# A graph layer's product moved ahead of its sum and kept by nodes, inside the loop that builds the adjacency matrix

**Trace summary.** One profiled execution on the slowest core, in us unless ns is written; L12 is line 12 of the kernel. 1 busy time (PEld: TensorE's weight loads), 2 busy tenths in 40 slices (PEclk: granted clock), 3 DMA queues, 4 the chain that ended last, 5 costly groups with the idle time before them and its releaser, 6 DMA issues.

```text
span 359.1 us, 7718 instructions
## 1 busy us (share of the span) xinstructions
PE 308.9 (86%) x2802; PEld 239.5 (67%) x2802; DVE 223.1 (62%) x545; ACT 151.3 (42%) x347; POOL 57.8 (16%) x111
## 2 busy tenths in 40 slices
PE   0854889998999999999999749969999899999840
PEld 0423888787989989888998734546666646666630
DVE  3667847779487779877883189552444454444583
ACT  1233343756547656665666466522222221111421
POOL 6602310512302110331010121201111000000001
PEclk9998558898589999999999867998999999999995
DMA  4560221332322533343332000000000000000022
GB/s 109 130 171 15 76 90 51 97 117 72 106 59 91 148 107 101 91 148 99 109 100 64 2 1 1 2 0 0 2 0 3 0 0 2 0 0 2 0 50 47
DMA packets 24562, 20.32 MB, mean 57 GB/s; under 512 B 9488, under 2 KB 23601, under 8 KB 24524
## 3 DMA queue, kind: packets, MB, share of 16 engines
q1 hardware_dynamic: 18544, 14.77, 14.8%
q0 software_dynamic: 1856, 3.80, 3.5%
q10 hardware_dynamic: 4124, 1.24, 1.5%
HBM read 18.78 MB, written 1.01 MB: 55 GB/s over the span
## 4 chain that ended last, share of the span: by engine, by line
PE 69%; DVE 17%; issue 4%; DMA 3%; ACT 3%; POOL 1%; PEld 0%; DVEq 0%; SPq 0%; PEldq 0%; ACTq 0%
PE PS L1214 19%; PE PS L1203 12%; PE PS L1294 11%; PE PS L1221 9%; PE PS L1343 5%; PE PS L1347 4%; DMA big<-in_dst,big 2%; PE PS L1358 2%; PE PS L1332 2%; DVE work L751 2%; PE PS L1236 1%; DVE rdeg L686 1%; DVE work L737 1%; ACT work L1112 1%; DMA big<-in_dst 1%
## 5 line engine op out<-in xcount | busy, mean ns | idle before, releaser
L1000 ACT ACTIVATE big<-PS 128x500 f16<-128x500 f32 (+2 forms) x163 | 83.5, 573 | 69.1 <-PE PS L1203 68.6
L686 DVE TENSOR_TENSOR rdeg<-work 128x1008 bf16<-128x1008 bf16 (+1 forms) x127 | 81.3, 686 | 37.6 <-PE PS L1203 36.6
L1294 PE MATMUL PS<-big,work 125*128 125x500 f16 (+1 forms) x350 | 70.9, 356 | 0.0
L1214 PE MATMUL PS<-work 128*64 128x25 f32 x1000 | 69.3, 226 | 0.0
L1214 PEld LDWEIGHTS PS<-work 128*64 128x64 f32 x1000 | 66.7, 149 | 2.8 <-issue 0.6
L1294 PEld LDWEIGHTS PS<-big,work 125*128 125x128 f16 x350 | 32.3, 97 | 33.0 <-issue 1.9
L1221 PE MATMUL PS<-big,work 125*128 125x250 f16 (+1 forms) x325 | 43.0, 290 | 1.3 <-DVEq L617 1.3
L1203 PE MATMUL PS<-rdeg 128*128 128x125 bf16 x401 | 35.3, 233 | 6.1 <-DVE rdeg L686 5.1
L811 DVE TENSOR_TENSOR work<-work,PS 125x256 f32<-125x256 f32 (+1 forms) x14 | 5.5, 392 | 52.1 <-ACT work L1112 51.9
L1221 PEld LDWEIGHTS PS<-big,work 125*128 125x128 f16 x325 | 32.7, 107 | 6.1 <-DVEq L617 1.7
L1203 PEld LDWEIGHTS PS<-rdeg 128*128 128x128 bf16 x401 | 26.6, 105 | 14.8 <-DVE rdeg L686 8.4
(11 more groups left out here) (192 smaller groups left out, 308.9 us busy)
## 6 DMA issues: line engine op xcount, KB each, us to landing
work<-in_edge_attr SPq DMA_DIRECT2D x101, 128.0 KB, 2.2
work<-in_edge_attr POOLq DMA_DIRECT2D x24, 128.0 KB, 2.9
X<-in_x ACTq DMA_DIRECT2D x1, 781.2 KB
out<-work SPq DMA_DIRECT2D x1, 500.0 KB
out<-work SPq DMA_DIRECT2D x1, 250.0 KB
big<-in_dst SPq DMA_DIRECT2D x1, 207.5 KB
big<-in_src SPq DMA_DIRECT2D x1, 207.5 KB
key_scratch<-big ACTq DMA_DIRECT2D x1, 207.5 KB
```

Source lines behind the costliest of these rows:

```text
L686: v.tensor_tensor(two[:, 0:m, 0:KW].rearrange("p g (k t) -> p g k t", t=2), codes[:, bass.ds(it * SG + first, m), :].unsqueeze(2).to_broad ...
L1000: act.activation(a3_unit(it, u, n), bank(UBANK[u % 5], n * P).rearrange("p (g s d) -> p s g d", g=n, d=GD), ACT.Copy).then_inc(unit_free, 1)
L1214: ins = mm(PS[H:128, 5, s * SD:(s + 1) * SD], ering[:, s, c, :], one_e[:, s, c, :], start=(c == 0), stop=(c == SC - 1))
L1294: ins = mm(bank(S % 2, w), parts[S // NT][0:P, s, :], a3_tile(t, s)[0:P], start=(s == 0), stop=(s == NB - 1))
```

**Old kernel.**

| what | value |
|---|---|
| time, median of 3 | 359.83 us |
| profiled execution, its own time | 360.86 us |
| span of the profile | 359.1 us |
| TensorE busy | 308.9 us (86%) |
| VectorE busy | 223.1 us (62%) |
| ScalarE busy | 151.3 us (42%) |
| GpSimd busy | 57.8 us (16%) |
| last build product ends (chain, 198.70 + 2.16) | 200.9 us |
| clock granted to TensorE, whole span | 0.907 |

**Reference program.**

```python
h = x @ W0.T
s = segment_sum(h[src], dst); cnt = segment_sum(1, dst)
x = layernorm(x + s / max(cnt, 1))            # first layer
h = x
for t in range(2):                            # two rounds
    a = concat([h[dst], h[src], e], 1) @ W_msg[t] + b_msg[t]
    act = segment_sum(a, dst) / max(deg, 1)
    h = gru_cell(act, h, W_ih[t], W_hh[t], b_ih[t], b_hh[t])
return layernorm(x + h)
```

**Patch.** The node features are transposed and multiplied by the first layer's weights in the first step (`x_tiles`, `y_tiles`), split into a high and a low f16 part (`y_high`, `y_rest`), and a column of ones is kept beside them. The sum over a block (`gcn_block`) takes the adjacency block as weights and yields nodes by features with the degree as the 129th column, in two sets of 25 products. VectorE takes it over two steps later, with division, residual and moments (`gcn_take`, `gcn_scale`), and ScalarE normalizes (`gcn_std`, `gcn_norm`). The transposes back, `gcn_dense`, `degrees`, the dummy products of `keep_clock` and the passes over all blocks behind the loop go. Edge features begin behind the third batch of a step, with the two sets of sums among the products that follow. All window positions are counted before the first codes; the key computation moves into the first step; SyncE's edge loads wait for the first gathered windows. The bias additions move from GpSimd to TensorE, and the split of the bias to VectorE in steps 7 and 8; the input checks are laid over more steps.

```diff
             sp.wait_ge(estart_ready, 1)
+            sp.wait_ge(kwin0_in, 2 * 16)
             load_windows(0, 0, SS_SP, False)
+            sp.wait_ge(key_ready, 1)
+            sp.dma_start(key_dram.rearrange("(p c) -> p c", c=EC), key[0:P, :]).then_inc(key_out, 16)
             with sp.Fori(1, ITS) as it:
...
-            dve.wait_ge(consts, 10)
+            dve.wait_ge(consts, 9)
             count(0)
             pointers(0, 1)
             count(1)
             pointers(5, 6)
+            for n in range(2, 6):
+                count(n)
+            pointers(1, 5)
             dve.wait_ge(est_t, 1)
             v.tensor_copy(estart_i[0:1, :], bank(0)[0:1, 0:NS]).then_inc(estart_ready, 1)
 
...
+            def y_rest(t):
+
+                blks = blocks_of(t)
+                n, sl = len(blks), slice(blks[0], blks[-1] + 1)
+                y = bank(4, n * 2 * H, P).rearrange("p (b f) -> p b f", b=n)
+                dve.wait_ge(yhi_ready, t + 1)
+                v.scalar_tensor_tensor(yparts[0:P, sl, H:2 * H], yparts[0:P, sl, 0:H], -LO, y[:, :, H:2 * H],
+                                       ALU.mult, ALU.add).then_inc(y_split, 1)
+
+            def gcn_take(i):
+
+                n = 2 if i < ITS else 1
+                sl = slice(2 * i, 2 * i + n)
+                S = bank(7, n * YW, P).rearrange("p (b f) -> p b f", b=n)
+                dve.wait_ge(gsum_ready, i + 1)
+                ch.add(v.tensor_scalar(rnode[0:P, sl], S[:, :, 2 * H], 1.0, None, ALU.max))
+                ch.done(v.tensor_scalar(gsum[0:P, 0:n, :], S[:, :, H:2 * H], 1.0 / LO, None, ALU.mult))
+                ch.add(v.reciprocal(rnode[0:P, sl], rnode[0:P, sl]))
+                v.tensor_tensor(gsum[0:P, 0:n, :], gsum[0:P, 0:n, :], S[:, :, 0:H], ALU.add).then_inc(gcn_done, 1)
+                dve.wait_ge(gcn_done, i + 1)
+                ch.wait()
+                for k in range(n):
+                    b = 2 * i + k
+                    ch.add(v.scalar_tensor_tensor(X0[0:P, b, :], gsum[0:P, k, :], rnode[0:P, b:b + 1], X0[0:P, b, :],
+                                                  ALU.mult, ALU.add))
+                ch.wait()
+                for k in range(n):
+                    ch.add(v.bn_stats(gst[0:P, k, :], X0[0:P, 2 * i + k, :]))
+                ch.wait()
+                for k in range(n):
+                    ch.add(v.bn_aggr(mv[0:P, 2 * i + k, :], gst[0:P, k, :]))
+                ch.wait()
+                dve.sem_inc(gvar_ready, 1)
+
+            def gcn_scale(i):
+
+                n = 2 if i < ITS else 1
+                sl = slice(2 * i, 2 * i + n)
+                dve.wait_ge(gstd_ready, i + 1)
+                ch.done(v.reciprocal(rstd[0:P, sl], rstd[0:P, sl]))
+                ch.done(v.scalar_tensor_tensor(nmean[0:P, sl], mv[0:P, sl, 0], -1.0, rstd[0:P, sl], ALU.mult, ALU.mult))
+                dve.sem_inc(normed, 1)
+
...
+                if at == (0, 3):
+                    y_rest(0)
+                if at == (0, 4):
+                    y_rest(1)
+                if at == (0, 5):
+                    y_rest(2)
+                    y_rest(3)
+                if at == (1, 0):
+                    y_rest(4)
+                if at == (1, 1):
+                    y_rest(5)
+                    y_rest(6)
...
+                if it >= 2 and i == 2:
+                    gcn_take(it - 2)
+                if it >= 2 and i == 5:
+                    gcn_scale(it - 2)
...
             def one_es(it, ns):
-                dve.wait_ge(esum_ready, it + 1)
+                if it:
+                    dve.wait_ge(e_used, it * SS)
...
+            gcn_take(ITS - 1)
+            gcn_scale(ITS - 1)
 
             def usual():
-                dve.wait_ge(gcn_used, ITS)
-                v.reciprocal(rnode[0:P, 0:NB - 1], rnode[0:P, 0:NB - 1]).then_inc(rn_ready, 1)
-                dve.wait_ge(rn_ready, 1)
-                split_rn(slice(0, NB - 1))
                 dve.wait_ge(unit_ready, UCREDIT + SU * ITS + LU)
-                dve.wait_ge(esum_ready, ITS + 2)
-                gcn_stats(0)
-                gcn_stats(1)
+                dve.wait_ge(e_used, EDGE_STEPS)
                 for t in range(NT):
-                    sl = slice(blocks_of(t)[0], blocks_of(t)[-1] + 1)
-                    dve.wait_ge(gstd_ready, t + 1)
-                    ch.done(v.reciprocal(rstd[0:P, sl], rstd[0:P, sl]))
-                    normalize(X0, blocks_of(t))
-                    dve.sem_inc(normed, 1)
+                    gcn_rest(t)
+                    if t == 0:
+                        gcn_take(ITS)
+                    if t == 1:
+                        gcn_scale(ITS)
+                        split_rn(slice(0, NB))
                     if t == 3:
-                        dve.wait_ge(gcn_used, ITS + 1)
-                        v.reciprocal(rnode[0:P, NB - 1:NB], rnode[0:P, NB - 1:NB]).then_inc(rn_ready, 1)
-                        dve.wait_ge(rn_ready, 2)
-                        split_rn(slice(NB - 1, NB))
-                    if t + 2 < NT:
-                        gcn_stats(t + 2)
-                    if t >= 1:
-                        gcn_rest(t - 1)
-                    if t == 4:
                         spread(0)
-                gcn_rest(NT - 1)
...
+            def x_back(t):
+
+                w = len(blocks_of(t)) * P
+                act.wait_ge(xt_ready, t + 1)
+                act.activation(HE[0:H, TILE * t:TILE * t + w], bank(7, w, H), ACT.Copy).then_inc(xt_copied, 1)
+
+            def y_high(t):
+
+                blks = blocks_of(t)
+                n, sl = len(blks), slice(blks[0], blks[-1] + 1)
+                act.wait_ge(yps_ready, t + 1)
+                act.activation(yparts[0:P, sl, 0:H], bank(4, n * 2 * H, P).rearrange("p (b f) -> p b f", b=n)[:, :, 0:H],
+                               ACT.Copy).then_inc(yhi_ready, 1)
+
+            def gcn_std(i):
+
+                sl = slice(2 * i, min(2 * i + 2, NB))
+                act.wait_ge(gvar_ready, i + 1)
+                act.activation(rstd[0:P, sl], mv[0:P, sl, 1], ACT.Sqrt, bias=eps_col[0:P, 0:1]).then_inc(gstd_ready, 1)
+
+            def gcn_norm(i):
+
+                act.wait_ge(normed, i + 1)
+                for b in range(2 * i, min(2 * i + 2, NB)):
+                    ins = act.activation(X0[0:P, b, :], X0[0:P, b, :], ACT.Identity, bias=nmean[0:P, b:b + 1],
+                                         scale=rstd[0:P, b:b + 1])
+                ins.then_inc(h0_ready, 1)
 
...
+                if it >= 2 and u == 6:
+                    gcn_std(it - 2)
+                if it >= 2 and u == (11 if it < ITS else 6):
+                    gcn_norm(it - 2)
...
+                    if it == 1 and u == 1:
+                        y_high(6)
+                    if it == 0 and u in (1, 3, 5, 7, 9):
+                        k = u // 2
+                        if k >= 1:
+                            y_high(k - 1 if u < 9 else 4)
+                        x_back(k if u < 9 else 5)
+                        if u == 7:
+                            y_high(3)
+                            x_back(4)
+                    if it == 0 and u == 9:
+                        y_high(5)
+                        x_back(6)
...
-                    act.wait_ge(esum_ready, ITS + 2)
-                    scale(0)
-                    scale(1)
-                    std(0, gvar_ready, gstd_ready)
-                    scale(2)
-                    std(1, gvar_ready, gstd_ready)
+                    act.wait_ge(unit_ready, UCREDIT + SU * ITS + LU)
                     for t in range(NT):
-                        if t + 3 < NT:
-                            scale(t + 3)
                         sl = slice(blocks_of(t)[0], blocks_of(t)[-1] + 1)
-                        act.wait_ge(normed, t + 1)
                         a.activation(parts[0][0:P, sl, 0:H], X0[0:P, sl, :], ACT.Copy).then_inc(h_ready, 1)
-                        if t == 0:
-                            gcn_sums(ITS, 1)
-                        if t + 2 < NT:
-                            std(t + 2, gvar_ready, gstd_ready)
-                        if t == 0:
-                            gcn_out(ITS, 1)
                         if t >= 1:
                             hand_over(0, t - 1, gen)
-                        if t == 5:
+                        if t == 1:
+                            gcn_std(ITS)
+                        if t == 3:
+                            gcn_norm(ITS)
+                        if t == 4:
                             spread(0)
...
+            def x_tiles(t):
+
+                pe.wait_ge(x_in, 16)
+                if t:
+                    pe.wait_ge(xt_copied, t)
+                for i, b in enumerate(blocks_of(t)):
+                    ins = nc.tensor.transpose(bank(7, 512, H)[:, i * P:(i + 1) * P], X0[0:P, b, :], ident[0:P, 0:P])
+                ins.then_inc(xt_ready, 1)
+
+            def y_tiles(t):
+
+                pe.wait_ge(xt_copied, t + 1)
+                if t:
+                    pe.wait_ge(y_split, t)
```

(192 more changed lines are left out.)

165 lines of the change are left out of this document (57 added, 108 removed).

**Predicted.** The prediction took TensorE to bound the settled loop before and VectorE after, with steps no shorter. Its terms summed as 359.8 + 3 - 3 + 2 - 2 - 5 = 355 us, range 344 to 363.

**Outcome.** New time over old: 1.0712, so slower.

The changed kernel took 386.4 us in the median of 4 runs (384.07 to 395.52), the kernel before 359.96 us. The ratio is 1.0712, with a 95% interval of 1.0618 to 1.0806. The profiled execution after took 395.52 us, some 11 us more than the two quickest; from 163 to 205 us in it the clock granted to TensorE was 0.59 in the mean.

What follows compares the result with a forecast made beforehand.

Steps and rivals of the forecast that it cites:

- The first step: First step: 25 transposes and 25 f32 products replace the dummy matmuls, partly at the low clock; +2 us.
- The start: Before the loop: edge loads wait for the gather of the first windows, whose 7.99 us should shorten; -3 us.
- A step: Settled loop: TensorE needs about 10.7 us, VectorE 12.2 us and becomes the limit; about +0.3 us on 11 steps, +3.
- The prediction's rival: Loop: VectorE's waits make a step 13 us, TensorE idles and falls to low clock; 366 us; chance of slower 0.23.
- Checks spread: Loop: input checks spread over more steps; -2 us.
- Behind the loop: Last build matmul to end of first sweeps: loses work on 25 blocks, keeps a two-block chain (4 us); -5 us.

**Why the prediction was wrong.**

The forecast was 355 us (344 to 363), faster; measured were 386.4 us, slower by 7.1% (6.2 to 8.1%). The main cause is TensorE at its low clock, and the largest loss at one place is the first step: there it works through 25 f32 transposes and 25 f32 products that the change adds (6.7 and 13.0 us), and the dummy products that keep the clock up in that work are gone. The step ends at 62.66 us instead of 48.96, 13.7 us later. With the dummies alone put back, the kernel took 374.6 us, 11.8 us less, and the step ended at 53.18 us. It takes both parts of the change: the kernel before without its dummies took 356.29 us, beside 359.99 us with them. A second loss of about that size lies in the later steps and behind them: with the old order of sums and edge features alone the kernel took 372.65 us, 13.75 us less, and with order and dummies 364.63 us.

- **The first step was put at +2 us. This is the term that failed most.** From VectorE's first codes to the end of the step it was 23.48 us before and 34.14 us after, +10.7 us. The prediction took the dummies away as so much work saved and counted the added products as partly at the low clock. With the dummies back the same stretch took 25.37 us, +1.9 us: the forecast size holds where the dummies stay. A tile of four blocks took 2.07 + 1.04 us without them and 1.14 + 0.62 us with them. The old first step had idle time to lose, 3.61 us before its fourth batch, and ran its edge products at the low clock in any case (4.46 us for 40, granted clock 0.50 from 38 to 56 us); the new one has TensorE busy nearly without a break from 32.1 to 64.5 us, so there each product's length counts.

- **The start was put at -3 us and came out at about +3 us.** The gather did shorten, 7.99 to 5.95 us. But the second round's weight products (`weights(1)`), with the bias products that the change moved to TensorE, now stand behind the transposes of the gathered window codes, from 22.07 to 27.1 us. VectorE may only write codes once TensorE has passed them and ScalarE has copied them out; it waited 5.1 us and began at 28.52 us, before at 25.48 us. The prediction has no term for this move.

- **A step was put at 12.2 us with VectorE as the limit; it took 13.07 us at the high clock.** VectorE's work was about as forecast: with 1.55 and 0.19 us of idle time in a step without input checks, it had some 11.3 us of work, and with checks, with 0.28 and 0.19 us idle, some 12.6. What was missed is the circle: from the end of the sums at 134.24 us VectorE's take-over of them (1.93 us), the codes of the next batch (1.28 us), and TensorE's products from there to the end of the next sums (9.58 us); with the gaps between them that is the 13.07 us, and TensorE is idle 1.56 us in each turn. Moving the take-over one batch later moved one of the three pauses with it and made the step 13.43 us; moving ScalarE's normalization to an earlier copy left 13.07 us and 1.56 us of pauses. With the sums ahead of the next codes TensorE has two pauses left and the step is 12.4 us where the clock is high.

- **A fall of the clock in the later steps was named, but as the less likely way.** The prediction's rival, VectorE's waits making a step of 13 us and TensorE falling to its low clock, has the mechanism; its 366 us left out the first step. In the profiled execution of 395.52 us, steps 8, 9 and 11 took 20.58, 20.26 and 16.10 us, together 17.7 us more than at 13.07 each. What makes the clock fall in one step and not in another is not shown: steps 2 to 6 had pauses of the same size and kept the high clock.

- **The old order made steps 1 to 7 no shorter.** They last 98.3 us after, 98.0 us with the old order, 96.3 us before, and 90.6 us in the kernel before without its dummies, where the clock, once up in step 1, did not fall again. With the old order the clock still falls for some 3 us in most steps, which then take 13.7 to 13.9 us, but no step runs at the low clock throughout. From the first edge products of step 7 to those of step 12 it is 64.4 us, against 83.6 us in the profile after; at 13.07 us a step that would be 65.4 us, so the clock is nearly all of this difference. TensorE also stands idle 2.45 us in place of 4.17 us before the recurrent rounds, as the last full sums end earlier. How much each of these has in an execution of 384.1 us, of which there is no profile, stays open.

- **Checks spread at -2 us came out, by luck.** From the first edge products of step 2 to those of step 5 it was 115.22 - 72.95 = 42.3 us before and 125.25 - 85.55 = 39.7 us after. But in the profile before TensorE's clock fell there, with 40 edge products in 4.46 us; in the kernel before without dummies, with the same checks and no such fall, the stretch took 108.78 - 71.92 = 36.9 us, 2.8 us less than after.

- **Behind the loop -5 us held in its direction.** From the last build product at 200.9 to the end of the first sweeps at 231.5 it was 30.6 us. After, from the last set of sums in the loop, which ends at 237.47 + 3.10 = 240.57, to 264.70 it is 24.1 us, 6.5 us less. From the last edge products, at 237.47, it is 27.2 us, 3.4 us less.

The Trainium skill, in "TensorE: Matmul & The Clock Gate", section "Part 1: The HAM clock gate (the "warmup" mystery)", says that "the default state is throttled, and activity releases the throttle". The run with the dummies agrees, 2.51 us for 40 edge products that took 4.46 us without them; but without them TensorE was busy 29.62 of 30.00 us at the low clock, so here being busy alone did not release it.

**What to carry to other kernels.**

Price work that moves into a start-up phase at the clock that the trace shows there, and look at what keeps this clock up before taking it out: dummy products that are worth nothing while an engine waits can be worth 9.5 us once the phase is full. Where an engine's result of one step is taken over by a second engine ahead of the next step's input, follow the circle once around with all its lengths; both engines can be under 95% busy, as here with 13.96 and 14.97 of 16.00 us, and the circle still set the step. Look through the diff for small products that pass from a hidden place to one in front of a credit or a signal.

**What the runs showed of the hardware.**

The record of the granted clock can miss a change. In the profile after it reads 1.00 from 30 to 60 us, while its products run at half their later rate; in the kernel in which VectorE takes the sums over one batch later, the same products, of the same lengths, stand beside a record of 0.50:

```profile
30.00:60.00 30.00, 29.61 (x186) 25.75 (x184) 12.65 (x23) 10.34 (x21) 6.17 (x6) 0.50 0.19 54
```

The lengths of equal products tell the level (2.4 or 1.2 GHz) more surely than the record. The Trainium skill warns in "TensorE: Matmul & The Clock Gate", section "Seeing it yourself", that on trn2 the recorded events of the clock gate were seen to be unreliable; this case agrees, with 1.00 and 0.50 beside 29.62 and 29.61 us of the same work.

The clock fell behind short pauses too, though not behind every one: with the normalization moved, pauses of 0.43 and 1.13 us in a step stood ahead of a fall after which 40 products took 4.46 us, and a kernel whose step at the high clock is the same 13.07 us took 399.55 us in place of 386.4. With the old order of sums and edge features it fell and rose again within a step: the granted clock was 0.55 from 106.5 to 110.3 us, and 25 sums took 2.64 us there in place of 1.63. And TensorE stayed at the low clock from 32.1 to 64.5 us, where it worked nearly without a break on the f32 tile products, one-hot products and edge products; with the dummy products ahead of them, it was at the high clock by 35 us and stayed there to the end of the first step.
